# The products with the values move ahead of the unit in each block of an attention loop

### What does this kernel compute?

```python
q = (x @ Wq).reshape(B, N, H, Dh).transpose(0, 2, 1, 3)
k, v = ...                                   # the halves of x @ Wkv, in the same form
s = jnp.einsum('bhid,bhjd->bhij', q * scale, k)
gm = jnp.max(s, axis=-1, keepdims=True)      # over the whole row, before the mask
p = jnp.where(causal_mask, 0.0, jnp.exp(s - gm))
num = jnp.einsum('bhij,bhjd->bhid', p, v)
out = num / (jnp.sum(p, axis=-1, keepdims=True) + EPS)
return out.transpose(0, 2, 1, 3).reshape(B, N, H * Dh) @ Wo + bo
...
x = x + attention(layernorm(x))
x = x + feed_forward(layernorm(x))
```

### What does the change do?

In each block the call of `values` is moved ahead of the call of `unit`. The order of instructions on the other engines is the same.

```diff
                     scores_of(block, 1)
                     if block >= 2:
                         transposes(block - 2, SECOND_T)
-                    unit(n, e)
                     if block >= 4:
                         values((block - 4) // 2, block % 2 == 1)
+                    unit(n, e)
             end = PAIRS * BLOCKS
             for block in (end, end + 1):
```

### What did one profiled run look like?

The page is one execution under the profiler, slowest core; times in us unless marked ns, Lnnn a source line. Parts: engine busy times, 40 slices in busy tenths (PEclk is TensorE's granted clock), DMA queues, the critical chain, the costliest instruction groups (busy, mean ns, idle before and its releaser), DMA issues.

```text
span 1282.8 us, 36752 instructions
## 1 busy us (share of the span) xinstructions
PE 1231.7 (96%) x14536; PEld 917.3 (72%) x14536; DVE 975.8 (76%) x2077; ACT 897.5 (70%) x1961; POOL 661.8 (52%) x814
## 2 busy tenths in 40 slices
PE   4899999999999999999999999999999999879898
PEld 2677777777777777777777777777777777568786
DVE  5877777777777777777777777777777778778985
ACT  2677777777777777777777777777777777634343
POOL 1665555555555555555555555555555554223232
PEclk8899999999999999999999999999999999979999
DMA  7211212221112222222222212212211122000000
GB/s 194 50 47 47 51 46 48 51 50 38 39 45 51 52 51 51 52 51 51 51 51 51 51 46 49 51 43 51 51 43 38 41 50 67 2 1 17 9 17 25
DMA packets 34341, 59.89 MB, mean 47 GB/s; under 512 B 7104, under 2 KB 17408, under 8 KB 34176
## 3 DMA queue, kind: packets, MB, share of 16 engines
q1 hardware_dynamic: 29952, 55.50, 17.9%
q10 hardware_dynamic: 4224, 2.10, 0.5%
HBM read 5.15 MB, written 2.10 MB: 6 GB/s over the span
## 4 chain that ended last, share of the span: by engine, by line
PE 88%; DVE 6%; ACT 2%; issue 2%; POOL 1%; DMA 1%; SPq 0%; DVEq 0%; POOLq 0%; ACTq 0%
PE s_ps L896 30%; PE o_ps L935 19%; PE turned L910 14%; PE m_ps L864 10%; PE m_ps L855 10%; PE turned L1080 2%; PE turned L1070 1%; DVE neg_max L643 1%; DVE xT L683 1%; PE turned L1082 1%; POOL probs L392 1%; PE s_ps L1040 1%; PE s_ps L1041 1%; PE s_ps L1042 1%; DVE stats L602 1%
## 5 line engine op out<-in xcount | busy, mean ns | idle before, releaser
L643 DVE TENSOR_REDUCE neg_max<-s_ps 128x1 f32<-128x1024 f32 x512 | 621.4, 1214 | 250.4 <-PE s_ps L896 250.2
L363 POOL TENSOR_SCALAR probs<-probs,rden 128x128 f32<-128x128 f32 (+7 forms) x512 | 375.1, 745 | 466.5 <-DVE rden L660 466.5
L453 ACT COPY probsT<-turned 128x128 f32<-128x128 f32 (+7 forms) x512 | 325.1, 635 | 206.9 <-PE turned L910 205.9
L444 ACT ACTIVATE probs<-s_ps,neg_max 128x1024 f32<-128x1024 f32 (+7 forms) x512 | 380.5, 743 | 57.8 <-DVE s_ps L649 31.5
L935 PE MATMUL o_ps<-probsT,v 128*64 128x128 f32 (+1 forms) x3456 | 293.9, 308 | 0.0
L910 PEld LDWEIGHTS turned<-ident,probs 64*128 64x128 f32 x4608 | 204.4, 138 | 109.1 <-issue 70.2
L935 PEld LDWEIGHTS o_ps<-probsT,v 128*64 128x64 f32 x3456 | 212.1, 137 | 92.9 <-issue 69.3
L910 PE MATMUL turned<-ident,probs 64*128 64x64 f32 x4608 | 239.2, 227 | 4.6 <-POOL probs L363 2.8
L896 PE MATMUL s_ps<-k_high,q_high 64*128 64x512 f32 x512 | 232.8, 455 | 8.9 <-DMA k_low_swap<-k_low 7.2
L896 PE MATMUL s_ps<-k_high_swap,q_high_swap 64*128 64x512 f32 x512 | 233.0, 455 | 0.8 <-ACT probs L444 0.6
L896 PE MATMUL s_ps<-k_low_swap,q_high_swap 64*128 64x512 f32 x512 | 201.6, 394 | 0.0
(11 more groups left out here) (130 smaller groups left out, 1524.7 us busy)
## 6 DMA issues: line engine op xcount, KB each, us to landing
q_high_swap<-q_high SPq DMA_DIRECT2D x64, 256.0 KB, 3.5
q_low_swap<-q_low SPq DMA_DIRECT2D x64, 256.0 KB, 4.4
k_high_swap<-k_high SPq DMA_DIRECT2D x64, 128.0 KB, 2.2
k_low_swap<-k_low SPq DMA_DIRECT2D x64, 128.0 KB, 2.3
stream<-in_L_attn_x SPq DMA_DIRECT2D x4, 512.0 KB, 6.2
out<-wqk ACTq DMA_DIRECT2D x8, 256.0 KB, 2.3
wo<-in_L_attn_Wo SPq DMA_DIRECT2D x1, 512.0 KB, 6.9
wqk<-in_L_attn_Wq SPq DMA_DIRECT2D x1, 448.0 KB, 6.5
```

Source lines behind the costliest of these rows:

```text
L363: nc.gpsimd.tensor_scalar(pr[:, 0:(t + 1) * P], pr[:, 0:(t + 1) * P], rden[:, s % STEPS:s % STEPS + 1], 1.0, ALU.mult, ALU.mult).then_inc( ...
L444: nc.scalar.activation(probs[s % P_SLOTS][:, 0:(t + 1) * P], s_ps[k][:, 0:(t + 1) * P], ACT.Exp, bias=neg_max[:, s % STEPS:s % STEPS + 1], ...
L453: nc.scalar.copy(probsT[group % 3][:, row:row + t + 1, block % 2, :].rearrange("p j (r q) -> p r j q", r=2), turned[:, :, 0:(t + 1) * DH]. ...
L643: nc.vector.tensor_reduce(neg_max[:, s % STEPS:s % STEPS + 1], s_ps[k][:], AX.X, ALU.max, negate=True)\
```

### What were the times without the change?

| what | us |
|---|---|
| time, median of 3 runs (1288.45 to 1288.85) | 1288.59 |
| the profiled execution: its own time | 1285.01 |
| the profiled execution: its span | 1282.8 |
| TensorE matmuls busy | 1231.7 (96%) |
| VectorE busy | 975.8 (76%) |
| ScalarE busy | 897.5 (70%) |
| GpSimd busy | 661.8 (52%) |

### Faster or slower?

Run time went up by 0.66%.

| | us |
|---|---|
| before, beside it: median of 4 runs (1288.45 to 1288.95) | 1288.72 |
| changed: median of 4 runs (1295.69 to 1298.91) | 1297.21 |
| changed: the profiled execution, its own time / its span | 1297.58 / 1295.4 |

The ratio is 1.0066 (95% interval 1.0049 to 1.0084): 8.5 us slower by the medians, 6.3 to 10.8 us by the interval. TensorE's matmuls are busy for nearly the same time (1235.4 us, before 1231.7) in a longer span.

A forecast was written before the change was run, and what follows sets the result against it. TensorE was taken to bound the touched stretch, with 88% of the chain of waits. Of 31 pairs times 0.2 to 0.25 us (6 to 8 us), 6 counted: 1288.6 + 6 = 1294.6, rounded to 1294.5 us; range 1288 to 1300.

The forecast's parts named there:

- The sum of work is unchanged: Whole stretch: no instruction added or removed; unit (about 1.08 us) and products (1.0 to 1.3 us) only change places.
- One wait is near: Fifth block: products would load at 624.72, but the heads are copied out of the output bank only at 624.92.
- In the first block of a pair nothing waits: First block of a pair: heads are copied by 607.44, before the long transposes end at 607.97, so no wait.
- The price is 0.20 to 0.25 us for each of 31 pairs: Fifth block of each pair: wait of at least 0.20 us, perhaps 0.25 with the signal; 6 to 8 us in total.
- some hundredths: Fifth block: the signal's share of the wait for the heads, raising 0.20 us to perhaps 0.25 us.
- A part may be absorbed: Blocks where scores wait 0.25 us for an exponential may absorb part of the 6 to 8 us; 6 us counted.
- The add behind a projection: VectorE's add after a projection was to start about where it started before; no time was counted for it.
- The way in which the loss was to vanish: Each 0.20 us delay disappears in the scores' 0.25 us wait for an exponential; the kernel ends at 1288.5 us.

### Why was the prediction right, and where its sum was off?

What was said, and what the runs showed:

- *The sum of work is unchanged, so only a new wait can move the time.* Right. With the new order in seven of the eight blocks and the old one in the fifth, the kernel took 1286.9 us against 1286.8 of the kernel before.
- *One wait is near: in the fifth block of a pair the products reach the output bank before ScalarE has copied the heads out of it, because it copies the unit's result first.* Right, and this is the main cause of the measured loss: TensorE waits for that copy 30 times, 8.3 us in total, and the fifth block grows by 0.36 us while no other moves by over 0.012 us. With the new order in the fifth block alone the kernel took 1295.7 us, the whole loss. With the full change, but the heads copied before the unit's result, it took 1286.0 us, again against 1286.8 of the kernel before.
- *In the first block of a pair nothing waits.* Right: there the products start 0.46 us (median) after the heads are copied.
- *The price is 0.20 to 0.25 us for each of 31 pairs.* The price is too low; this is the term that was mis-sized. Before the change the matmul behind the long transposes started 0.07 us ahead of their modelled end (median), after it 0.275 us behind, 0.345 us in all. 0.20 us of that is the late copy, as reckoned. The rest, from the end of the copy to the first product, was put at some hundredths and is 0.145 us. The count is one too high: in the last pair nothing is filled, no unit's result is copied ahead of the heads, and TensorE waits in 30 pairs.
- *A part may be absorbed, since scores wait 0.25 us for an exponential in some blocks, so about 6 us.* Wrong in this part: nothing was absorbed, as the 0.25 us were not slack of that size but idle time of the weight load alone (see below). The sixth block, right behind that wait, takes 3.921 us instead of 3.918.
- *The add behind a projection starts about where it started.* Not quite: from 60 to 1110 us VectorE's adds now wait for the projection 31 times, 7.1 us in total, where they did not wait before. It costs nothing; the blocks with a projection, the third and the eighth, moved by 0.010 and 0.003 us.

The forecast of 1294.5 us is thus 2.7 us short of the measured 1297.2 us: 30 pairs times 0.345 us are 10.4 us, not 6. The medians show 8.5 us; what makes the 1.9 us between the two stays open. The way in which the loss was to vanish, in waits of the scores for an exponential, was not open either, since those waits were mostly the weight load's.

On the slack: the 0.25 us were read from the row of the weight load. The row of the matmuls shows no wait there; the scores start before the modelled end of those ahead. In the first block of a pair, before the change:

```profile
606.42 0.40 PE L896 MATMUL s_ps<-k_low_swap,q_high_swap 64*128 64x512 f32 x1
606.63 0.50 PE L896 MATMUL s_ps<-k_high,q_high 64*128 64x512 f32 x1
606.97 0.39 PE L896 MATMUL s_ps<-k_high,q_low 64*128 64x512 f32 x1
```

From 60 to 1110 us the matmuls of the scores waited for an exponential only 4 times, 1.6 us in total. By their starts, which lie up to 0.33 us apart in such a block (median) and 0.24 us in one whose weight load doesn't idle, about 0.1 us is lost there, an estimate. Behind the wait for the heads the first such block is the seventh, and it gave nothing back: its weight load idles 0.35 us before and after the change, and the starts lie 0.34 and 0.33 us apart. By the program the exponentials that it waits for are made from the scores of the sixth block, which themselves come later; that this is the reason was not tested.

On the 0.145 us: the Trainium skill's page "Perfetto Trace Analysis", section "Summary: the profiler window per engine type", says that the travel of a semaphore's signal lies outside the window that the profile reports for ScalarE and for TensorE alike. The trace agrees so far as there is an unreported gap between the copy's end and the product's start. It isn't one figure in these runs: behind the copy of the unit's result, in the kernel before with the two copies exchanged, the fill starts 0.053 us after the copy's end. What makes 0.145 us of it for the products wasn't separated.

### What carries over to other kernels?

When two pieces of work on the bounding engine change places, list for each the buffer that it overwrites and the copy that empties it; here the piece whose buffer is emptied first had to go first, and changing the order on one engine alone can break a match that the other engine's order had made. A wait that used to be hidden behind a neighbour costs the time by which the release is late, plus the lag of the signal, plus the overlap with the work before that is lost. Here those were 0.13, 0.145 and 0.07 us, for each of 30 pairs. And idle time in the weight load's row need not be slack of the engine: before counting on it, look whether the matmuls waited too.

### What was not expected of the hardware?

Idle time of the weight load moved to other work and to another releaser without any cost. These are waits of the weight loads of the products (`o_ps`) and of the transposes (`turned`), before and then after, from 60 to 1110 us:

```profile
PEld o_ps L935 <- issue: 68.7, 241, 0.3
PEld turned L910 <- issue: 66.9, 241, 0.4
...
PEld turned L910 <- POOL probs L363: 4.4, 8, 1.1
```

```profile
PEld turned L910 <- POOL probs L363: 75.3, 93, 1.1
PEld turned L910 <- issue: 46.2, 154, 0.8
...
PEld o_ps L935 <- issue: 11.7, 31, 0.4
```

GpSimd's scaling seems to hold up TensorE for 71 us more. The matmul's own waits for it are 1.5 us before and 1.6 us after. The three kinds add up to 140.0 us before and 133.2 us after: before, the products stood behind the unit and the short transposes behind the products, and the weight loads of both idled; now the short transposes stand behind the unit and have nearly all of the idle time. In a fifth block after the change their weight load idles 0.81 us until 632.92, while the fill's matmuls ahead run until 632.99, so it costs nothing. In 93 places the idle time is charged to GpSimd's signal. The waits of the matmul, and the length of the blocks, are what to read.
